# A four-layer graph network on one core: the second gather pass goes by block size, with the two-layer network run inside it

**Profiler page.** The page is one execution under the profiler, slowest core; times in us unless marked ns, Lnnn a source line. Parts: engine busy times, 40 slices in busy tenths (PEclk is TensorE's granted clock), DMA queues, the critical chain, the costliest instruction groups (busy, mean ns, idle before and its releaser), DMA issues.

```text
span 8349.6 us, 181053 instructions
## 1 busy us (share of the span) xinstructions
PE 5550.0 (66%) x18689; PEld 4049.5 (48%) x18690; DVE 5173.1 (62%) x20421; ACT 1743.3 (21%) x7061; POOL 6004.2 (72%) x6306
## 2 busy tenths in 40 slices
PE   6677777777465655655736666666665777777775
PEld 4455455445344444444524544445444555555554
DVE  5555555655666666666665555555556777777677
ACT  2000000000222222222320111111112333333334
POOL 5777777777577777777437777777776777777774
PEclk7555555655555555555656666666665555555555
DMA  4544444344333333333223333333332333333332
GB/s 107 104 95 98 93 97 96 94 94 97 96 82 81 82 81 81 82 81 82 53 74 80 82 82 82 82 81 82 82 82 62 69 70 68 70 68 70 69 69 64
DMA packets 977758, 680.64 MB, mean 82 GB/s; under 512 B 749197, under 2 KB 849757, under 8 KB 977692
## 3 DMA queue, kind: packets, MB, share of 16 engines
q0 software_dynamic: 226320, 388.68, 21.1%
q10 hardware_dynamic: 579188, 256.12, 12.1%
q1 hardware_dynamic: 172184, 35.17, 2.1%
HBM read 564.19 MB, written 115.11 MB: 81 GB/s over the span
## 4 chain that ended last, share of the span: by engine, by line
POOL 54%; issue 26%; PE 6%; DMA 5%; DVE 4%; DVEq 2%; POOLq 1%; ACT 1%; SPq 1%; ACTq 0%
POOL gathered_rows L632 41%; POOL R L632 13%; PE PS L756 3%; DMA R<-table,staged_index 2%; DMA gathered_rows<-table,staged_index 2%; DVEq L1379 1%; DVEq L1387 1%; PE PS L744 1%; PE PS L730 0%; POOLq L630 0%; SPq L537 0%; DVE work L1399 0%; DVE R L1468 0%; PE PS L684 0%; PE PS L726 0%
## 5 line engine op out<-in xcount | busy, mean ns | idle before, releaser
L632 POOL DMA_INDIRECT gathered_rows<-table,staged_index x4689 | 4461.7, 952 | 1700.2 <-issue 1383.2
L756 PE MATMUL PS<-gathered_rows,work 128*128 x6656 | 2097.5, 463 | 1147.1 <-DVE work L1399 531.8
L756 PEld LDWEIGHTS PS<-gathered_rows,work 128*128 128x128 f32 x6656 | 1580.2, 296 | 1922.4 <-issue 1887.2
L632 POOL DMA_INDIRECT R<-table,staged_index x1563 | 1486.4, 951 | 510.9 <-issue 454.7
L756 PE MATMUL PS<-work 128*128 128x96 f32 x3328 | 1170.8, 475 | 799.7 <-ACT work L1066 780.9
L830 PE MATMUL PS<-gathered_rows,work 128*128 128x98 f32 x3328 | 1171.2, 471 | 477.2 <-ACT gathered_rows L1216 391.5
L756 PEld LDWEIGHTS PS<-work 128*128 128x128 f32 x3328 | 833.8, 311 | 1136.9 <-ACT work L1066 1089.9
L1422 DVE TENSOR_TENSOR R<-R,PS 128x96 f32 (+1 forms) x3328 | 1012.1, 304 | 461.2 <-PE PS L756 356.3
L1399 DVE TENSOR_SCALAR work<-iota,dst_in_block 128x128 f32<-128x128 f32 x3328 | 991.2, 298 | 402.5 <-issue 392.7
L830 PEld LDWEIGHTS PS<-gathered_rows,work 128*128 128x128 f32 x3328 | 856.3, 318 | 648.9 <-ACT gathered_rows L1216 411.9
L1414 DVE TENSOR_TENSOR work<-gathered_rows,R 128x96 f32<-128x96 f32 x1664 | 434.3, 261 | 668.5 <-ACTq L993 647.7
(11 more groups left out here) (363 smaller groups left out, 3820.6 us busy)
## 6 DMA issues: line engine op xcount, KB each, us to landing
edge_products<-R ACTq DMA_DIRECT2D x416, 192.0 KB
R<-edge_products ACTq DMA_DIRECT2D x1664, 48.0 KB
gathered_rows<-table,staged_index POOLq DMA_INDIRECT x4689
R<-dst_rows_of_step ACTq DMA_DIRECT2D x208, 256.0 KB
R<-in_eaT ACTq DMA_DIRECT2D x416, 64.0 KB
R<-table,staged_index POOLq DMA_INDIRECT x1563
staged_index<-src_of_tile SPq DMA_DIRECT2D x588, 4.0 KB
table<-R SPq DMA_DIRECT2D x7, 1344.0 KB, 10.0
```

The costliest lines, as they stand in the source:

```text
L632: pool.indirect_dma_start(ering[L][:, k % SLOTS[L], 0:W], None, tab[L], bass.IndirectOffsetOnAxis(ap=ib[:, k % COLS:k % COLS + 1], axis=0) ...
L756: pe.matmul(PS[:, k % 4, 0:W], sel[:, k % 4, :], rhs, start=True, stop=True).then_inc(summed[L], 1)
```

**Old kernel.**

| quantity | before |
|---|---|
| median of 3 runs | 8349.7 us (8348.3 to 8351.34) |
| the profiled execution's own time, and its span | 8351.46 us, 8349.6 us |
| busy, share of the span: PE, DVE, ACT, POOL | 66%, 62%, 21%, 72% |
| chain that ended last: POOL, issue, PE, DMA, DVE | 54%, 26%, 6%, 5%, 4% |
| gathers `L632` into `gathered_rows`: count, mean | 4689, 952 ns |

**Reference program.**

```python
N, E, D = 12500, 200000, 96        # nodes, edges (sorted by dst), features
h = relu(layernorm(x)); x = x + concat(h, segment_sum(h[src] * w, dst)) @ mlp_w.T + mlp_b   # layer 0
h = relu(layernorm(x))                                                                      # layer 1
msg  = relu(h[src] + edge_attr @ We + be)
y    = h + segment_sum(msg, dst)
y    = relu(y @ W1 + b1) @ W2 + b2
x    = x + relu(batchnorm(y))        # mean and variance over all nodes
h = relu(layernorm(x)); x = x + (h + segment_softmax_sum(relu(h[src]), dst)) @ W + b        # layer 2
h = relu(layernorm(x)); x = x + tanh(attention(h @ W, src, dst) + bias)                     # layer 3
```

**Change tried.** Pass two now takes its tiles in the order by size. The order's tables (block, row slot, tile and last step) are stored and loaded before pass two instead of before pass three, with one more row, the edge-product number of each step. The gather's source indices by size are turned and copied inside the normalisation ahead of pass two, and stored and staged before its first gather. The ring of pass two has 16 rows instead of 32. `dense` is gone: a finished block goes through turn, product, ReLU and product in jobs of the pass (one block per round of 16 steps, 11 rounds behind), and the last five blocks in a tail.

```diff
-SLOTS = (32, 32, 16, 64)
+SLOTS = (32, 16, 16, 64)
...
             for L in range(4):
-                if L == 2:
-                    sp.wait_ge(added, 2 * (STEPS + 1))
-                    sp.wait_ge(s_rstored, 16 * 7)
-                    for i, t in enumerate((block_of_step, slot32_of_step, t1_of_step, done_of_tile)):
+                if L == 1:
+                    sp.wait_ge(added, STEPS + 1)
+                    sp.wait_ge(s_rstored, 16 * 8)
+                    for i, t in enumerate((block_of_step, slot32_of_step, t1_of_step, done_of_tile, product_of_step)):
                         sp.dma_start(t, rows_dram[i:i + 1, :]).then_inc(s_rloaded, 16)
+                    for c in range(TURN_AT):
+                        table_rows(1, c)
                     sp.wait_ge(s_idx, 32)
                 if L == 3:
                     sp.wait_ge(added, 3 * (STEPS + 1))
                     for i, t in enumerate((block_of_step, t1_of_step, done_of_tile)):
                         sp.dma_start(t, rows_dram[5 + i:6 + i, :]).then_inc(s_rloaded, 16)
                 for h in range(COLS // HALF):
-                    stage_indices(idx2_dram if L == 2 else idx_dram, h, h * HALF)
+                    stage_indices(idx2_dram if L in (1, 2) else idx_dram, h, h * HALF)
 
                 if L == 0:
                     for c in range(TURN_AT, CH):
                         first_table(c)
                 elif L < 3:
-                    for c in range(CH):
-                        if L == 1:
-                            sp.wait_ge(ln_scl, CH + c + 1)
-                        else:
-                            sp.wait_ge(tab2_ready, c + 1)
-                        sp.dma_start(tab[L].rearrange("(b p) f -> p b f", p=P)[:, c * DU:(c + 1) * DU, :],
-                                     (H, A2)[L - 1][:, c * DU:(c + 1) * DU, :]).then_inc(tab_wr[L], 16)
+                    for c in range(TURN_AT if L == 1 else 0, CH):
+                        table_rows(L, c)
                 if L == 1:
                     sp.dma_start(wst[:, :], head_dram.broadcast_to([P, SW])).then_inc(s_nbl, 16)
-                if L >= 2:
-                    sp.wait_ge(s_rloaded, (16 * 4, 16 * 7)[L - 2])
...
+                def layer_turn(g):
+                    pe.wait_ge(d_st, layer_job(g, NB))
+                    pe.transpose(PS[0:D, 4, 0:P], layer_place[0][0][:, 0:D], ident[:, :]).then_inc(d_tr, 1)
+
+                def layer_first(g):
+                    pe.wait_ge(d_tc, layer_job(g, NB))
+                    pe.matmul(PS[0:D, 5, 0:P], w1[:, :], layer_place[0][1][0:D, :], start=True, stop=True).then_inc(d_m1, 1)
+
+                def layer_second(g):
+                    pe.wait_ge(d_re, layer_job(g, 0))
+                    pe.matmul(PS[0:D, 6, 0:P], w2[:, :], layer_place[0][2][0:D + 1, :], start=True, stop=True).then_inc(d_m2, 1)
+
...
-                    pipelined(pe, (0, sum_tile))
+                    with_jobs(pe, [(0, sum_tile)], None, [(6, 0, layer_turn), (10, 0, layer_first), (14, 0, layer_second)])
+                    for i in TAIL:
+                        pe.wait_ge(d_st, NB + LAYER_TAIL + i + 1)
+                        pe.transpose(PS[0:D, i, 0:P], layer_place[i][0][:, 0:D], ident[:, :]).then_inc(d_tr, 1)
+                    for i in TAIL:
+                        pe.wait_ge(d_tc, NB + LAYER_TAIL + i + 1)
+                        pe.matmul(PS[0:D, (5 + i) % 8, 0:P], w1[:, :], layer_place[i][1][0:D, :], start=True, stop=True).then_inc(d_m1, 1)
+                    for i in TAIL:
+                        pe.wait_ge(d_re, LAYER_TAIL + i + 1)
+                        pe.matmul(PS[0:D, 2 + i, 0:P], w2[:, :], layer_place[i][2][0:D + 1, :], start=True, stop=True).then_inc(d_m2, 1)
...
+            act.wait_ge(src_c, 2 * len(SETS))
+            act.dma_start(idx2_dram, idx2).then_inc(s_idx, 16)
             for q in range(4):
                 act.wait_ge(ee_out[q], 16 * ITERS + 16)
+            act.wait_ge(ea_mm, 4 * ITERS)
+            act.wait_ge(s_rloaded, 16 * 5)
             for k in range(RING):
                 load_edge_products(0, k)
-            act.wait_ge(src_c, 2 * len(SETS))
-            act.dma_start(idx2_dram, idx2).then_inc(s_idx, 16)
-            pipelined(act, (0, follow_steps(1)), (0, relu_message), (-RING, load_edge_products))
+
+            def stage_layer(g):
+                b = act.value_load(block_of_job[:, bass.DynSlice(g, 1)], min_val=0, max_val=NB - 1)
+                act.wait_ge(added, g * RING + (STEPS + 2))
+                act.copy(layer_place[0][0][:, 0:D], A[:, bass.DynSlice(b, 1), :].rearrange("p a f -> p (a f)")).then_inc(d_st, 1)
+
+            def relu_layer(g):
+                act.wait_ge(d_m1, layer_job(g, NB))
+                act.activation(layer_place[0][2][0:D, :], PS[0:D, 5, 0:P], ACT.Relu, bias=b1c[:, 0:1],
+                               accum_out=st1[0:D, bass.DynSlice(g + (-WAIT), 1)]).then_inc(d_re, 1)
...
+            with_jobs(act, [(0, follow_steps(1)), (0, relu_message), (-RING, load_edge_products)], None, [(4, 0, stage_layer), (12, 0, relu_layer)])
             act.wait_ge(added, 2 * (STEPS + 1))
-            dense(1)
-            act.wait_ge(d_m2, NB)
-            act.activation(raw[0:D, 0, 0:z.LAST], rT[0:D, (DU - 1) % 4, 0:z.LAST], ACT.Copy, accum_out=st1[0:D, NB - 1:NB]).then_inc(bn_act, 1)
+            act.wait_ge(d_m2, LAYER_TAIL)
+            for i in TAIL:
+                b = act.value_load(block_of_job[:, bass.DynSlice(ITERS + i, 1)], min_val=0, max_val=NB - 1)
+                act.copy(layer_place[i][0][:, 0:D], A[:, bass.DynSlice(b, 1), :].rearrange("p a f -> p (a f)")).then_inc(d_st, 1)
+            act.wait_ge(s_bnp, 1)
+            for i in TAIL:
+                at = LAYER_TAIL + i
...
+                    s = dve.snap(nats[k], min_val=0, max_val=STEPS - 1) if L > 0 else g * RING + k
...
                     dve.wait_ge(ln_scl, 2 * CH)
+                    dve.wait_ge(s_rloaded, 16 * 5)
                     dve.tensor_copy(acc, H).then_inc(added, 1)
+                    dve.memset(layer_place[0][2][D:D + 1, :], 1.0)
+                    dve.wait_ge(tab_wr[1], 16 * CH)
...
+                def layer_copy(g):
+                    dve.load(job_reg, block_of_job[:, bass.DynSlice(g, 1)])
+                    dve.wait_ge(d_tr, layer_job(g, 4 + NB))
+                    dve.tensor_copy(layer_place[0][1][0:D, :], PS[0:D, 4, 0:P]).then_inc(d_tc, 1)
+
+                def layer_rows(g):
+                    b = dve.snap(job_reg, min_val=0, max_val=NB - 1)
+                    dve.wait_ge(d_m2, layer_job(g, 0))
+                    dve.tensor_copy(YB[:, bass.DynSlice(b, 1), :].rearrange("p a n -> p (a n)"), PS[0:D, 6, 0:P]).then_inc(d_po, 1)
...
-                    pipelined(dve, (0, one_hot), (0, pre_message), (3, add), load=load_blocks_and_slots)
+                    with_jobs(dve, [(0, one_hot), (0, pre_message), (3, add)], load_by_size_and_slots, [(8, 0, layer_copy), (1, 1, layer_rows)])
+                    dve.wait_ge(added, 2 * (STEPS + 1))
+                    dve.load(regs[0:TAILN], block_of_job[:, bass.DynSlice(ITERS, TAILN)])
+                    block = [dve.snap(regs[i], min_val=0, max_val=NB - 1) for i in TAIL]
+                    link(dve.memset(layer_ones, 1.0))
+                    dve.nop(nofuse=True).then_inc(s_bnp, 1)
+                    for i in TAIL:
+                        dve.wait_ge(d_tr, 4 + NB + LAYER_TAIL + i + 1)
+                        dve.tensor_copy(layer_place[i][1][0:D, :], PS[0:D, i, 0:P]).then_inc(d_tc, 1)
+                    for i in TAIL:
+                        dve.wait_ge(d_m2, LAYER_TAIL + i + 1)
+                        dve.tensor_copy(YB[:, bass.DynSlice(block[i], 1), :].rearrange("p a n -> p (a n)"), PS[0:D, 2 + i, 0:P]).then_inc(d_po, 1)
...
+            def convert_by_size():
+                dve.wait_ge(s_er, 16 * 3 * SCH)
+                dve.tensor_copy(psrc, psrc.bitcast(I32)).then_inc(src_f, 1)
+
+            def copy_by_size():
+                dve.wait_ge(s_rstored, 16 * 8)
+                copy_sets(idx2, (4, 5, 6, 7), src_t, len(SETS), src_c)
+
+            norm(1, extra={4: convert_by_size, 5: copy_by_size})
             dve.wait_ge(s_stat, 16 * 8)
-            dve.wait_ge(s_rstored, 16 * 7)
-            dve.wait_ge(s_er, 16 * 3 * SCH)
-            dve.tensor_copy(psrc, psrc.bitcast(I32)).then_inc(src_f, 1)
-            copy_sets(idx2, (4, 5, 6, 7), src_t, len(SETS), src_c)
             steps(1)
-            dense(1)
 
             link(dve.memset(bs[:, 0:1], 1.0))
```

More of the change, by code:

```diff
@@ L122, in build @@
         est = R[:, M0 + 4 * P:M0 + 4 * P + 16 * D].rearrange("p (q t f) -> p q t f", q=4, t=4)
-        eer = R[:, M0 + 4 * P + 16 * D:M0 + 4 * P + 32 * D].rearrange("p (k f) -> p k f", f=D)
+        eer = R[:, M0:M0 + RING * D].rearrange("p (k f) -> p k f", f=D)
         wquad = R[:, M0 + 4 * P + 32 * D:M0 + 4 * P + 36 * D]
@@ L136, in build @@
         gathered = sb("gathered_rows", [P, 32 * (D + 2)])
```

(92 more changed lines are left out.)

**Effect.** Run time went up by 3.4%.

The kernel became slower: 8629.4 us (8627.6 to 8644.3, 4 runs) against 8349.6 us, a ratio of 1.0338 (95% interval 1.0325 to 1.035), where 8283 us was forecast.

What follows compares the result with a forecast made beforehand. The prediction took GpSimd's queue of row gathers to bound both middle passes. Its terms, 8349.7 - 83 (network stage) + 9 (tail) + 9 (later start), gave 8285 us; it forecast 8283 us, range 8262 to 8308.

Steps and rivals of the forecast that it cites:

- the second pass keeps its pace, and the jobs fit into the slack: Pass two: GpSimd's gathers still set the pace, about 1960 us for 1563 gathers; VectorE, ScalarE and TensorE absorb the jobs.
- The comparison with the third pass: Pass three, already by size with 16-row ring and jobs, issues 1279 gathers in 1600 us; pace unchanged despite 28.6 us waits.
- The rival named: Pass two: free-row waits add to issue time, 5% on 1960 us, +98 us, ending about 8380 us; chance of slower 0.04.
- The stage taken away: Network stage behind pass two, about 83 us on the path, goes; a five-block tail of 9 us stays; saved 74 us.
- The later start: Before pass two's first gather: sorted source rows turned, copied, stored and loaded back, estimated 9 us more.
- The jobs: Pass two, per 16 steps: two VectorE copies, two ScalarE operations, three TensorE products, expected to fit into the slack.

**Why the prediction was wrong.**

**The main cause.** The second pass became bound by VectorE's instruction queue, which loads the step's numbers into registers. The change needs a third row of numbers (the natural step number, which picks the one-hot's destinations), loads it twice per 8 steps, and makes nearly every load longer: four loads of 0.81 us per 8 steps instead of two of 0.60 us. A round of 16 steps rose from 18.8 to 22.3 us, and the gathers of the pass from 1958 to 2301 us, against 8350 us for the whole kernel before and 8629 us after. With these loads left out and all else of the change kept, the kernel took 8278 us; with one of the two equal loads dropped, 8453 us; with all four kept but reading partition 0 alone, which made them 0.60 us long, 8488 us; with the loads alone put into the kernel before, and no jobs, 8636 us (one execution). All of these but the one of 8453 us build other one-hot matrices than the right ones, but as many and of the same shape.

**The failed step: "the second pass keeps its pace, and the jobs fit into the slack".** I took VectorE's slack from its idle time (522 of 1600 us spent waiting for rows) and charged against it only the new operations: two copies of 0.29 us per round. The register loads are not counted as busy and stand in no row of busy time, and I did not count them although the diff adds them. They act on the engine all the same: at one such point VectorE ended a sum at 3016.2 us and began the next message sum at 3020.1 us, with one operation of 0.29 us between. The Trainium skill gives a floor of about 600 ns for one such load ("DMA: Bandwidth & Descriptors", Latency and other measured facts). The loads of 8 numbers agree with that, at 0.593 to 0.609 us in the second pass before the change and 0.81 us after it. Loads of one number do not: they took 0.32 us and more on VectorE's queue (third pass of the changed kernel) and 0.28 to 0.30 us on ScalarE's (second pass of the kernel before), and there the measurement decides. The Trainium skill also says that other engine instructions can be read and queued while a control instruction executes ("Advanced Engine Details and Errata", Sequencer Loop). The trace agrees in that a load began at 3017.3 us, while the one-hot before it ran until 3017.56 us. But the message sum came only after all the loads ahead of it, so VectorE stood still.

**The comparison with the third pass misled.** That pass, with a ring of 16 and jobs, does issue 1279 gathers in 1600 us, and I took it for proof. But a step there has two VectorE operations, 0.65 us busy, where one in the second pass has three, 0.81 us. And its first two VectorE stages lie two steps apart, so each row is loaded once, two loads per 8 steps; in the second pass both stages have lag 0 and the loading code runs for both. With the double call taken out, the kernel took 8453 us, 176 us less than as changed. The third pass also had the longer load in it before the change: 0.81 us for each of its two loads per 8 steps, against 0.60 us in the second pass.

**The rival named was the wrong one, and too small.** I had put the other side down to waits for free rows, +98 us. Those waits did appear, 304 us in 1600, but as an effect: with a ring of 32 rows the kernel took 8630 us and the waits were 303 us.

**The stage taken away: right within 5 us.** I reckoned 83 us for the network stage less 9 us for the tail, 74 us net. Where the pass keeps its pace (the changed kernel with the natural numbers left out) the gap between the last gather of pass two and the first of pass three fell from 199.5 to 121.0 us, 78.5 us. In the changed kernel it fell by only 66.2 us, as the steps lag further behind: the last sum ended 21.9 us after the last gather, against 8.8 us before. The tail, from the last sum to the last copy, took 8.9 us (4477.8 to 4486.7 us).

**The later start: right within 3 us.** Expected +9 us, measured +11.8 us (2142.3 to 2154.1 us). I had sized this by the bytes and a guess for the copies. In the chain of waits, the normalisation ended 5.2 us later (2140.6 against 2135.4 us), the store of the sorted source rows then took 4.03 us and SyncE's issuing 2.3 us, and the last table parts took 6.30 us, against 6.07 us before. The start moves by some 4 us from one execution to another (2138.6 us in the kernel before with the loads added, 2149.7 us in the changed kernel with a ring of 32), so the agreement says no more than that. (The terms of my sum gave 8285 us; nothing was given for the 2 us to the 8283 us forecast.)

**The jobs: nearly free.** With GpSimd setting the pace they cost nothing that shows (1274 gathers in 1600 us against 1278). They also put a register load of their own on VectorE's queue, 0.53 us once per round, which I had not counted either. With VectorE's queue setting the pace, a round took 22.3 us with jobs, order by size and ring of 16, and 21.6 us with the loads alone, 0.7 us or some 70 us over 104 rounds.

**What stays open.** Once per 8 steps VectorE waits about 0.9 us for ScalarE's signal in the slowed pass. In the kernel before with the loads added, the chain of waits from 3003.5 to 3007.6 us runs through ScalarE's queue at this point: from the first message sum after the loads to a register load of 0.55 us, four issues of edge-product loads of 0.34 us, each behind its ReLU, and a register load of 0.29 us, and then to the signal. No run changed any of these. Without counting it, my sum for the kernel before with the added loads (16.6 to 18.2 us a round) fell short of the 21.6 us measured.

**What to carry to other kernels.**

Before work is moved into a pass bound by another engine, add up each engine's instruction stream, register loads included, and not its busy time alone: four loads of 0.81 us per 8 steps are 3.2 us, half of what the three operations of those steps take (8 x 0.81 us busy). When a helper hangs a load on "the stage with the smallest lag", check what it does when two stages share that lag. A pass that runs well in the same form is evidence only if its instruction stream per step is the same.

**What the runs showed of the hardware that was not expected.**

The length of a register load on VectorE's queue depends on which partition the load before it read. Where all of them read partition 0, one load of 8 numbers takes 0.60 us (pass two before: 593 to 609 ns). Where loads from partitions 0 and 64 follow each other, they take 0.81 us, also those from partition 0 (808 to 824 ns). With three loads per 8 steps in the order 0, 64, 0, the first, which follows one from partition 0, had a median of 0.63 us and the other two 0.81 us:

```profile
L1387 DVEq TENSOR_LOAD <-rows_of_step x155: 612/627/826, 2405.7 to 3996.6; - x155
...
L1391 DVEq TENSOR_LOAD <-rows_of_step x155: 810/810/824, 2406.4 to 3997.3; - x155
...
L1395 DVEq TENSOR_LOAD <-rows_of_step x155: 808/810/818, 2407.4 to 3998.3; - x155
```

Moving the source of one row to partition 0, at the same number of loads, brought all of them back to a median of 0.60 us, and the kernel gained 159 us.

Not every change of partition costs this. The jobs load one number, the block's, from partition 96. In pass two of the changed kernel this load follows one from partition 0, in pass three one from partition 64:

```profile
L1456 DVEq TENSOR_LOAD <-rows_of_step x89: 524/529/540, 2419.9 to 4384.8; - x89
...
L1496 DVEq TENSOR_LOAD <-rows_of_step x93: 320/329/449, 4812.2 to 6559.0; - x93
```

The difference is again 0.20 us. And the load of 8 numbers from partition 64 that comes next after the job's load in pass two took 0.61 us, as at 3005.0 and 3027.4 us, where the one behind a load from partition 0 took 0.83 us, at 3016.2 us. So among partitions 0, 64 and 96, a change from or to partition 0 cost 0.2 us and one between 64 and 96 cost nothing. What makes the difference is not known from these runs.
